# A two-layer transformer on eight cores: early table load, first weights on two queues, more zero products, key blocks as one masked product, later waits and new orders

### What is the reference?

```python
x = L0_attn_x                                        # (8, 512, 128) float32
x = x + _L0_attn_ref(_layernorm(x), ...)             # h = y + attention(layernorm(y, g, b)); h + ffn(layernorm(h, g2, b2))
x = x + _L0_ffn_ref(_layernorm(x), router_w, w1, w2) # 8 experts, silu, best 2 of 8, weights normed
x = x + _L1_attn_ref(_layernorm(x), ...)             # windowed attention + attention to every 128th key
x = x + _L1_ffn_ref(_layernorm(x), We, be, Wg, bg)   # 8 linear experts, best 2 of 8

def attention(x, wq, wk, wv, wo):                    # 16 heads of 8 features
    ...
    q = apply_rope(q, cos, sin)
    k = apply_rope(k, cos, sin)
    mask = (j <= i) & (i - j <= WINDOW_PER_SIDE)     # window of 128 tokens
    scores = jnp.einsum('bqhd,bkhd->bhqk', q, k) * scale
    ...
    return out @ wo

# the first mixture of experts
h = jax.nn.silu(jnp.einsum('td,edf->etf', flat, w1))
y = jnp.einsum('etf,efd->etd', h, w2)
out = jnp.einsum('etd,te->td', y, cw)
```

### What does the change do?

- The load `front` (queries, keys, values and norm weights of layer 0) becomes `front_k` (keys and norm weights) on SyncE's queue and `front_q` (queries and values) on ScalarE's; `rope0` moves from ScalarE's queue to SyncE's, behind `front_k`.
- ScalarE's step `begin`, an Exp of one column, comes first in its list.
- The zero products ahead of the first steps of TensorE are 16, 4 and 10 where they were 10, 2 and 8.
- GpSimd makes a mask of heads (`key_mask`), and VectorE's key blocks of a half are one tensor_tensor product with it where they were four tensor_scalar products. Those of ScalarE and GpSimd stay.
- `moe_up`, `moe_down` and `expert` wait for a low part only before the products that read it; `moe_down` runs its three sets of products one after another over all four places.
- `h_plus_x` is a step of its own on GpSimd.
- All four orders are new.

```diff
-        wq, wqs, wk, wks, wv, ln = cols("front", D, D, D, D, D, 4)
+        wk, wks, ln = cols("front_k", D, D, 4)
+        wq, wqs, wv = cols("front_q", D, D, D)
...
-        WARM = (10, 2, 8, 0, 0)
+        WARM = (16, 4, 10, 0, 0)
...
+        kmask = sb("key_mask", [P, 4, KB], F16)
...
             sp.dma_start(xin[:, til(0)], x_v[:, til(0)]).then_inc(s_xin[0], 16)
-            load("front")
+            load("front_k")
+            load("rope0")
             load("small")
             load("masks")
...
             def project(L, H):
-                pe.wait_ge(s_in["second" if L else "front"], 16)
+                pe.wait_ge(s_in["second" if L else "front_k"], 16)
...
                     pe.matmul(pair(5)[:, 1], wks, ft[:, tok(H)], start=True, stop=True).then_inc(s_kproj, 1)
+                    pe.wait_ge(s_in["front_q"], 16)
                     pe.matmul(pair(6)[:, 0], wq, ft[:, tok(H)], start=True, stop=True)
...
             def moe_up(H, e):
...
                 if e == 0:
-                    pe.wait_ge(s_low3, done("moe_low", H))
+                    pe.wait_ge(s_f3, done("moe_features", H))
...
-                    for n, (a, b) in enumerate(PRODUCTS):
+                    for n, (a, b) in enumerate(UP_PRODUCTS):
+                        if e == 0 and m == 0 and n == 2:
+                            pe.wait_ge(s_low3, done("moe_low", H))
...
             def moe_down(H, e):
...
-                pe.wait_ge(s_hlo, u + 1)
-                for j in range(2):
-                    for m in range(2):
-                        for n, (a, b) in enumerate(PRODUCTS):
+                pe.wait_ge(s_hhi, u + 1)
+                for n, (a, b) in enumerate(PRODUCTS):
+                    if n == 2:
+                        pe.wait_ge(s_hlo, u + 1)
+                    for j in range(2):
+                        for m in range(2):
...
             def expert(j, half):
...
                 if half == 0:
-                    pe.wait_ge(s_low5, done("last_low", j))
+                    pe.wait_ge(s_high5, j + 1)
...
                 for i, (a, w) in enumerate(PRODUCTS):
+                    if half == 0 and i == 2:
+                        pe.wait_ge(s_low5, done("last_low", j))
...
             act.dma_start(IN["ident"][:], src["ident"]).then_inc(s_in["ident"], 16)
-            act.dma_start(IN["rope0"][:], src["rope0"]).then_inc(s_in["rope0"], 16)
+            act.dma_start(IN["front_q"][:], src["front_q"]).then_inc(s_in["front_q"], 16)
             act.dma_start(xin[:, til(1)], x_v[:, til(1)]).then_inc(s_xin[1], 16)
...
             def blocks_dve(L, H, g):
-                dve.wait_ge(s_in["small"], 16)
+                dve.wait_ge(s_kmask, 1)
...
-                for h in range(4):
-                    ins = dve.tensor_scalar(kd[0:PAIR, g, blk(H), h, :],
-                                            kq[0:PAIR, g, 0, tok(H)].rearrange("p (b k) -> p b k", k=KB),
-                                            own_head[0:PAIR, h:h + 1], None, ALU.mult)
-                ins.then_inc(s_blocks_dve, 1)
+                keys = kq[0:PAIR, g, 0, tok(H)].rearrange("p (b k) -> p b k", k=KB)
+                dve.tensor_tensor(kd[0:PAIR, g, blk(H)], keys.unsqueeze(2).broadcast_to([PAIR, NBH, 4, KB]),
+                                  kmask[0:PAIR].unsqueeze(1).broadcast_to([PAIR, NBH, 4, KB]), ALU.mult).then_inc(s_blocks_dve, 1)
...
+            def key_mask():
+                pool.wait_ge(s_in["small"], 16)
+                copy(kmask[:], own_head.unsqueeze(2).broadcast_to([P, 4, KB])).then_inc(s_kmask, 1)
```

More of the change, by code:

```diff
@@ L42 @@
 PRODUCTS = ((0, 0), (0, 1), (1, 0))
+UP_PRODUCTS = ((0, 0), (1, 0), (0, 1))
 LATER_FILLS = [list(range(w, min(w + PB, HEADS))) for w in range(0, HEADS, PB)]
@@ L91 @@
[L91 to L110, removed]
+    warm(0) turn_half(0,0) warm(1) project(0,0) warm(2) spread(0,0,0) spread(0,0,1) spread(0,0,2) spread(0,0,3) v(0,0)
@@ new lines @@
+    turn_half(0,1) max(0,0,0) max(0,0,1) max(0,0,2) max(0,0,3) max(0,1,0) project(0,1) max_rows(0,0) max(0,1,1)
+    max(0,1,2) exp(0,0,0) exp(0,0,1) exp(0,0,2) spread(0,1,0) spread(0,1,1) spread(0,1,2) max(0,1,3) pv(0,0,0) v(0,1)
+    max(0,1,4) pv(0,0,1) pv(0,0,2) max(0,1,5) spread(0,1,3) max(0,2,0) max_rows(0,1) max(0,2,1) max(0,2,2) exp(0,1,0)
+    exp(0,1,1) max(0,2,3) out(0,0) exp(0,1,2) exp(0,1,3) max(0,2,4) max(0,2,5) pv(0,1,0) pv(0,1,1) exp(0,1,4)
+    pv(0,1,2) max_rows(0,2) pv(0,1,3) pv(0,1,4) max(0,3,0) turn_tile(1,0) exp(0,2,0) exp(0,2,1) max(0,3,1) out(0,1)
@@ new lines @@
+    exp(0,2,2) exp(0,2,3) max(0,3,2) max(0,3,3) pv(0,2,0) pv(0,2,1) max(0,3,4) max(0,3,5) exp(0,2,4) turn_tile(1,1)
+    pv(0,2,2) pv(0,2,3) max_rows(0,3) pv(0,2,4) ffn_up(0,0) ffn_up(0,1) ffn_up(0,2) exp(0,3,0) exp(0,3,1) out(0,2)
+    exp(0,3,2) ffn_down(0) exp(0,3,3) exp(0,3,4) pv(0,3,0) pv(0,3,1) pv(0,3,2) pv(0,3,3) pv(0,3,4) turn_tile(1,2)
+    turn_half(2,0) out(0,3) moe_up(0,0) route_logits(0) moe_up(0,1) turn_tile(1,3) moe_up(0,2) ffn_up(1,0) ffn_up(1,1)
+    ffn_up(1,2) moe_up(0,3) moe_down(0,0) moe_down(0,1) ffn_down(1) moe_up(0,4) moe_up(0,5) moe_down(0,2)
@@ new lines @@
+    moe_down(0,3) moe_up(0,6) moe_up(0,7) turn_half(2,1) moe_down(0,4) moe_down(0,5) route_logits(1) moe_up(1,0)
+    moe_up(1,1) moe_down(0,6) moe_down(0,7) moe_up(1,2) moe_up(1,3) moe_down(1,0) moe_up(1,4) moe_down(1,1)
+    turn_half(3,0) moe_up(1,5) project(1,0) moe_down(1,2) moe_down(1,3) moe_up(1,6) moe_up(1,7) moe_down(1,4)
+    spread(1,0,0) spread(1,0,1) moe_down(1,5) spread(1,0,2) spread(1,0,3) moe_down(1,6) moe_down(1,7) max(1,0,0)
+    max(1,0,1) v(1,0) max(1,0,2) max(1,0,3) turn_half(3,1) max(1,1,0) max(1,1,1) max_rows(1,0) project(1,1) max(1,1,2)
@@ new lines @@
+    exp(1,0,0) exp(1,0,1) max(1,1,3) max(1,1,4) spread(1,1,0) spread(1,1,1) spread(1,1,2) exp(1,0,2) spread(1,1,3)
+    max(1,1,5) g_scores max_rows(1,1) v(1,1) max(1,2,0) pv(1,0,0) max(1,2,1) pv(1,0,1) pv(1,0,2) exp(1,1,0) exp(1,1,1)
+    max(1,2,2) max(1,2,3) g_turn exp(1,1,2) max(1,2,4) max(1,2,5) g_out exp(1,1,3) exp(1,1,4) max(1,3,0) max(1,3,1)
+    max_rows(1,2) pv(1,1,0) pv(1,1,1) max(1,3,2) max(1,3,3) pv(1,1,2) pv(1,1,3) max(1,3,4) max(1,3,5) exp(1,2,0)
+    exp(1,2,1) out(1,0) exp(1,2,2) max_rows(1,3) pv(1,1,4) pv(1,2,0) pv(1,2,1) pv(1,2,2) turn_tile(4,0) exp(1,2,3)
@@ L111 @@
+    exp(1,2,4) logits(0) out(1,1) exp(1,3,0) exp(1,3,1) expert(0,0) expert(0,1) turn_tile(4,1) pv(1,2,3) pv(1,2,4)
+    pv(1,3,0) logits(1) exp(1,3,2) out(1,2) exp(1,3,3) exp(1,3,4) pv(1,3,1) pv(1,3,2) pv(1,3,3) pv(1,3,4)
+    turn_tile(4,2) logits(2) out(1,3) expert(1,0) expert(1,1) turn_tile(4,3) expert(2,0) logits(3) expert(2,1)
+    expert(3,0) expert(3,1)
 """
 ACT_ORDER = """
-    features(0,0) high_k(0) high_q(0) rows_act(0,0,0) rows_act(0,0,2) rows_act(0,0,3) blocks_act(0,0,2) v_place(0,0)
@@ L115 @@
[L115 to L119, removed]
@@ L125 @@
[L125 to L129, removed]
@@ L130 @@
-    weighed(0,4) weighed(0,7) weighed(0,6) features_tile(1,1) exp(1,3,1) exp(1,3,2) exp(1,3,3) exp(1,3,4)
-    gate_exp(1,1) features_tile(1,2) gate_exp(1,2) weighed(1,4) weighed(1,6) weighed(1,5) features_tile(1,3)
-    weighed(1,7) gate_exp(1,3) weighed(2,4) weighed(2,5) weighed(2,6) weighed(2,7)
+    begin features(0,0) high_k(0) high_q(0) rows_act(0,0,0) rows_act(0,0,2) rows_act(0,0,3) blocks_act(0,0,2)
+    features(0,1) v_place(0,0) max_rows(0,0) high_k(1) high_q(1) exp(0,0,0) exp(0,0,1) exp(0,0,2) rows_act(0,1,0)
@@ new lines @@
+    rows_act(0,1,2) blocks_act(0,1,1) blocks_act(0,1,2) max_rows(0,1) rows_act(0,1,3) exp(0,1,0) exp(0,1,1)
+    v_place(0,1) exp(0,1,2) exp(0,1,3) exp(0,1,4) max_rows(0,2) features_tile(0,0) exp(0,2,0) exp(0,2,1) exp(0,2,2)
+    exp(0,2,3) exp(0,2,4) features_tile(0,1) ffn_tanh(0,0) max_rows(0,3) ffn_tanh(0,1) ffn_tanh(0,2) exp(0,3,0)
+    exp(0,3,1) exp(0,3,2) exp(0,3,3) exp(0,3,4) features_tile(0,2) moe_features(0) moe_tanh(0,0) features_tile(0,3)
+    gate_exp(0,0) hidden_high(0,0) moe_tanh(0,1) ffn_tanh(1,0) moe_tanh(0,2) hidden_high(0,1) ffn_tanh(1,1)
@@ new lines @@
+    ffn_tanh(1,2) moe_tanh(0,3) hidden_high(0,2) hidden_high(0,3) moe_tanh(0,4) moe_tanh(0,5) hidden_high(0,4)
+    hidden_high(0,5) moe_tanh(0,6) moe_tanh(0,7) moe_features(1) hidden_high(0,6) hidden_high(0,7) moe_tanh(1,0)
+    moe_tanh(1,1) hidden_high(1,0) hidden_high(1,1) gate_exp(0,1) moe_tanh(1,2) moe_tanh(1,3) moe_tanh(1,4)
+    hidden_high(1,2) features(1,0) hidden_high(1,3) moe_tanh(1,5) high(0) hidden_high(1,4) hidden_high(1,5)
+    moe_tanh(1,6) moe_tanh(1,7) hidden_high(1,6) rows_act(1,0,0) hidden_high(1,7) rows_act(1,0,2) rows_act(1,0,3)
@@ new lines @@
+    blocks_act(1,0,1) blocks_act(1,0,2) v_place(1,0) features(1,1) max_rows(1,0) high(1) exp(1,0,0) exp(1,0,1)
+    rows_act(1,1,0) rows_act(1,1,2) exp(1,0,2) blocks_act(1,1,1) rows_act(1,1,3) max_rows(1,1) g_exp blocks_act(1,1,2)
+    exp(1,1,0) g_rows exp(1,1,1) exp(1,1,2) v_place(1,1) g_copy max_rows(1,2) exp(1,1,3) exp(1,1,4) exp(1,2,0)
```

(63 more changed lines are left out.)

51 lines of the change are left out of this document (10 added, 41 removed).

### What did one profiled run look like?

The page is one execution under the profiler, slowest core; times in us unless marked ns, Lnnn a source line. Parts: engine busy times, 40 slices in busy tenths (PEclk is TensorE's granted clock), DMA queues, the critical chain, the costliest instruction groups (busy, mean ns, idle before and its releaser), DMA issues.

```text
span 152.8 us, 5442 instructions; the slowest of 8 cores (147.6 to 152.8 us)
## 1 busy us (share of the span) xinstructions
PE 129.9 (85%) x2246; PEld 88.9 (58%) x2246; DVE 112.9 (74%) x333; ACT 85.4 (56%) x193; POOL 82.8 (54%) x131
## 2 busy tenths in 40 slices
PE   6749776889999997899988792987999999999950
PEld 2235334475878885679777571734786775864310
DVE  0316879799694878699998889797978665487393
ACT  0042763799465463756766784857988545641420
POOL 6630299339959966498678469110078121522540
PEclk9999999599999999999999999599999999997796
DMA  6699940000000000000000000000000000000001
GB/s 95 172 287 334 306 185 0 4 6 0 9 4 4 0 4 4 0 0 0 4 2 0 4 0 0 4 0 0 6 4 4 4 4 2 4 17 0 0 17 34
DMA packets 2883, 5.84 MB, mean 38 GB/s; under 512 B 422, under 2 KB 1702, under 8 KB 2600
## 3 DMA queue, kind: packets, MB, share of 16 engines
q1 hardware_dynamic: 2012, 4.76, 9.8%
q10 hardware_dynamic: 848, 0.75, 2.5%
HBM read 5.25 MB, written 0.26 MB: 36 GB/s over the span
## 4 chain that ended last, share of the span: by engine, by line
PE 56%; DVE 18%; ACT 9%; issue 6%; DMA 4%; POOL 4%; DVEq 0%; SPq 0%; ACTq 0%
PE banks L599 6%; PE banks L623 6%; PE banks L560 5%; PE banks L626 5%; PE banks L762 5%; DMA in_front<-w_front 4%; POOL moe_hidden_pair L1263 3%; DVE k_blocks L993 3%; DVE acc L1129 2%; PE banks L669 2%; PE banks L604 2%; PE banks L572 2%; PE banks L760 2%; DVE moe_hidden L1118 2%; PE banks L507 2%
## 5 line engine op out<-in xcount | busy, mean ns | idle before, releaser
L1002 DVE TENSOR_REDUCE maxima<-banks 128x3 f32<-128x480 f32 (+2 forms) x44 | 25.7, 610 | 5.0 <-PE banks L572 3.9
L857 ACT ACTIVATE probs<-banks 128x512 f32<-128x512 f32 (+1 forms) x36 | 20.1, 585 | 10.7 <-PE banks L604 9.8
L1263 POOL TENSOR_TENSOR moe_hidden_pair<-moe_hidden,moe_hidden_pair 128x512 f16<-128x512 f32 x16 | 18.3, 1158 | 8.5 <-ACT moe_hidden_pair L788 8.5
L1239 POOL TENSOR_SCALAR k_blocks<-k_q_rows,in_small 96x256 f16<-96x256 f16 x16 | 7.8, 503 | 23.1 <-ACT k_q_rows L788 23.1
L560 PE MATMUL banks<-k_blocks,k_q_rows 96*32 96x480 f16 (+3 forms) x224 | 18.1, 328 | 1.8 <-DVE maxima L1002 1.6
L719 PE MATMUL banks<-m_pair,moe_hidden_pair 128*128 128x128 f16 x192 | 13.6, 227 | 3.5 <-DVE acc L1129 2.7
L623 PE MATMUL banks<-probs,v_blocks 128*32 128x128 f32 (+3 forms) x448 | 15.9, 237 | 0.0
L719 PEld LDWEIGHTS banks<-m_pair,moe_hidden_pair 128*128 128x128 f16 x192 | 11.9, 102 | 5.3 <-DVE acc L1129 3.8
L626 PE MATMUL banks<-probs,in_small 128*32 128x128 f32 (+3 forms) x304 | 15.0, 265 | 0.0
L599 PE MATMUL banks<-k_q_rows,k_blocks 100*128 100x128 f16 (+3 forms) x224 | 13.8, 200 | 1.2 <-ACT k_q_rows L788 1.0
L788 ACT ACTIVATE k_q_rows<-banks 96x512 f16<-96x512 f32 (+1 forms) x20 | 11.5, 587 | 5.7 <-PE banks L581 3.6
(11 more groups left out here) (163 smaller groups left out, 302.1 us busy)
## 6 DMA issues: line engine op xcount, KB each, us to landing
in_m<-w_m SPq DMA_DIRECT2D x2, 1024.0 KB, 13.7
in_dense<-w_dense SPq DMA_DIRECT2D x1, 612.0 KB, 11.3
in_rope<-w_rope ACTq DMA_DIRECT2D x2, 256.0 KB, 8.8
in_we<-w_we SPq DMA_DIRECT2D x1, 512.0 KB, 15.2
in_second<-w_second SPq DMA_DIRECT2D x1, 328.0 KB, 14.7
in_front<-w_front SPq DMA_DIRECT2D x1, 322.0 KB, 6.7
in_masks<-w_masks SPq DMA_DIRECT2D x1, 272.0 KB, 9.0
out_dram<-a SPq DMA_DIRECT2D x4, 64.0 KB, 1.5
```

The costliest lines, as they stand in the source:

```text
L857: act.activation(probs[:, n_fill % 3, 0:n], bank(2 + n_fill % 2)[:, 0:n], ACT.Exp, scale=SCALE).then_inc(s_exp, 1)
L1002: dve.tensor_reduce(mx[:, J, heads[0]:heads[0] + n], bank(n_fill % 2)[:, 0:wide * n].rearrange("p (a b) -> p a b", a=n), AX.X, ALU.max).th ...
L1263: pool.tensor_tensor(hp[:, u % 2, 1], hs[:, u % 2], hp[:, u % 2, 0], ALU.subtract).then_inc(s_hlo, 1)
```

### How long did it take before?

| | us |
|---|---|
| time, median of 3 runs (lowest, highest) | 154.84 (154.37, 155.25) |
| time of the profiled execution | 154.7 |
| its span on the slowest core, core 6 (cores from 147.6) | 152.8 |
| TensorE busy | 129.9 (85%) |
| VectorE busy | 112.9 (74%) |
| ScalarE busy | 85.4 (56%) |
| GpSimd busy | 82.8 (54%) |
| the chain that ended last: TensorE, VectorE, ScalarE | 56%, 18%, 9% of the span |
| in that chain: GpSimd's `hidden_low`; VectorE's key blocks | 3%; 3% |

### What happened to the run time?

New time over old: 0.9459, so faster.

| | before | after |
|---|---|---|
| time, median of 4 runs (lowest, highest), us | 154.68 (154.37, 155.25) | 146.69 (145.76, 146.83) |
| ratio, 95% interval | | 0.9459 (0.9403, 0.9514) |
| time of the profiled execution, us | 154.7 | 146.67 |
| span of its slowest core; fastest core, us | 152.8; 147.6 | 144.9; 142.7 |
| TensorE busy on the slowest core, us | 129.9 | 126.6 |

Medians and ratios of the experiments leave out executions in which one die ran longer than the other at a lower granted clock.

What follows compares the result with a forecast made beforehand. No single limit: TensorE busy 25.63 of 26 us from 114 to 140, VectorE 27.27 of 30 from 72 to 102. 154.8 - 2.0 - 1.0 - 1.0 = 150.8, some gain kept back: 151.4 us, range 148.6 to 154.2.

Steps and rivals of the forecast that it cites:

- the start: Kernel start: keys' weights loaded apart, table loaded early, features at about 7.3 us, faster first projections; counted 2.0 us.
- the key blocks: Mixture of experts: one product of about 1.2 us for four taking 3.02, four other blocks 0.3 slower; net 1.0 us.
- strongest way to the other side: Zero products hold TensorE to 8.3 us, x's second half lands later, orders open gaps: 156.0 us; slower given 0.10.
- sixteen zero products: At the start: they may lift TensorE's lower rate sooner and halve the first projections, about 1 us more.
- The later waits for GpSimd's low parts: Waiting only before the third set of products frees part of GpSimd's 3% of the chain: 1.0 us.
- The orders: The new orders of the engines' steps were counted as nothing by themselves.

### Why was the prediction wrong in its size?

The main cause of the 8.0 us: VectorE's key blocks, made as four products each, collided with GpSimd's work, and the one masked product takes that away. The kernel before with the start of the change alone (table first, weights in two loads, more zero products) took 152.55 us; with the masked product too, in the old orders and without the later waits, it took 146.60 us. These are ratios to the kernel before of 0.9904 and 0.9525, so behind the start the product is worth 5.9 us, and the start 1.5. The whole change took 146.69 us. (The second kernel also has two smaller edits of the change: another order of the products within `moe_up` and `moe_down`, and `h_plus_x` as a step of its own. They were not run alone. They come into play only behind the attention of layer 0, and from the first gate step to the key block in the mixture both kernels took 30.0 us.) Along the slowest cores of the kernels before and after, 3.2 us of the difference stand ahead of the first gate step (58.1 for 61.3 us), 2.2 between it and the last scale step, and 2.5 behind; about 1.1 of these last are one more half-rate stretch, from 139.7 us, that the slowest core before had and the other seven had not.

The 5.9 us have two parts, read from traces and core times and not run apart:

- On every core, the mixture. There the block took 3.02 us beside GpSimd's subtraction and 0.68 as one product. From the first gate step to the last scale step it is 34.45 us instead of 36.1, and what follows is about 0.6 us shorter, so some 2.3 us. Moving the four products away from the subtraction, in the kernel before, gave much the same on each core and 2.8 us in all (ratio 0.9821).
- On the slowest cores, the attention of layer 0. With the start alone the median core was 2.9 us faster than before (147.6 for 150.5), the slowest only 1.4 (150.7 for 152.1), which fits the half-rate stretches of 6.8 us that single cores show from about 31 us on, behind the second half's key block. In the kernel with the weights alone in two loads such a stretch cost a core 2.7 us. With the masked product no core of the two profiled kernels in the old orders has it, and the slowest core is 0.7 us above the median one (144.5 and 143.8), where it was 3.1. So the masked product also let the start's gain reach the end.

Step by step:

- That the gain would come from the start and from the key blocks, and the way it would go, was right.
- The key blocks were put at 1.0 us net. This is the step that failed: they gave 5.9. It had the collision in the mixture (3.02 us beside GpSimd's subtraction), but took the product at about 1.2 us there and charged the other blocks 0.3 us each. The product took 0.68 us, beside the subtraction too, and at most 1.1 anywhere, where four had taken 0.86 without a collision. Its own terms do not give its sum either: 1.8 less half of four times 0.3 is 1.2, not 1.0.
- It had no term for the clock of single cores, nor for a second collision once the start comes sooner. The metric is the slowest of eight cores, so a stretch that only some cores catch can count in full.
- Not every such stretch costs the same. The one behind the collision in the mixture (95.3 to 98.7 us at 1.2 GHz on the slowest core, after TensorE had waited 2.75 us) stood on four of eight cores, and from the block to the last scale step they took 6.1, 6.1, 6.15 and 6.6 us, the four without it 6.1.
- The start was put at 2.0 us. Alone it gave 1.5 (ratio 0.9904), and with it undone the kernel after lost 1.9 by the times (some 3 by the ratios, 0.9653 and 0.9459), so its size was nearly right. But a wait taken off the front was not simply kept: the second half's key block then began at 25.6 instead of 30.1 us (medians of the cores), fell beside GpSimd's splitting of weights, and took 1.0 to 2.3 us instead of 0.86.
- That sixteen zero products lift TensorE's rate sooner was right: in the kernel before three of eight cores reach full rate only at 13.4 to 14.0 us, in the kernel with the zero products alone all by 7.1 us. On the slowest cores of the kernels before and after, the keys' two projections took 1.19 and 1.06, then 0.67 and 0.59 us. The zero products alone gave 1.2 us (ratio 0.9923).
- The later waits for GpSimd's low parts were put at 1.0 us, and this missed too. They gave nothing: 146.60 us without them, 146.90 with them, in the same orders. The 3% of the chain that GpSimd holds were read as time to be had; but VectorE sets the pace there (27.27 of 30 us busy), and GpSimd's subtractions, now back to back, made two small gate steps of VectorE take 1.80 us instead of 0.35.
- The orders were counted as nothing by themselves, and measured so: all parts in the old orders give a ratio of 0.9531 (0.9466 to 0.9597), the whole change 0.9459 (0.9403 to 0.9514). They do take the block away from the subtraction, but the masked product had already made that needless. With four products again in the new orders the kernel took 147.04 us. Gains that remove the same wait do not add.
- Of the strongest way to the other side none came: the second half of x landed sooner, not later (8.7 us where it was 9.9 on the slowest cores, 8.4 where it was 9.1 by the median), and the zero products ended at 7.7 us, since they sped up on the way.

The collision is a matter of an interface that both engines use. The Trainium skill says, in "SBUF — State Buffer", section "Who interferes with whom", that VectorE's tensor_scalar in a two-port mode takes a port pair shared with GpSimd, that whoever issues first keeps the pair for the whole instruction, and that an operation with two inputs in SBUF contends with a GpSimd instruction that reads SBUF. The traces agree: four separate products let GpSimd in between them and waited three times (1253, 1189 and 534 ns instead of 276), while the one product, which began 0.03 us ahead of the subtraction, was not held, and GpSimd's two subtractions took 2.78 instead of 2.27 us.

What stays open: the masked product was not run in layer 0 alone and in the mixture alone, so the split of its 5.9 us rests on the reading above, and why cores of one execution differ in where their half-rate stretches lie was not tried. The link from the collision in the attention to the stretch behind it holds in the old orders only: with four products again in the new orders that block took 2.1 to 2.6 us on the eight cores, and none fell to half rate behind it.
